# Products of constants in front of nine waits of TensorE

## The chip, the cores and the metric

The kernel runs on one core of one Trainium2 chip, as one program. The time is the device time of one execution in microseconds (us), from the runtime's own measure; the median of three timed runs before the change is 435.57 us (434.67 to 435.61). The profile is of one further execution, which took 433.95 us.

## The reference

Two decoder layers on x of shape (4, 256, 128) in f32, each a chain of three residual steps, each behind a layer norm of x:

```python
x = x + _L0_attn_ref(_layernorm(x), ...)             # Mamba-2: conv, SSD in chunks, gate, rms norm, projection
x = x + _L0_xattn_ref(ctx_1024, _layernorm(x), mask_BxS2_bk0, ...)  # 8 heads of 64, keys of context and latents, q and k l2-normalized
x = x + _L0_ffn_ref(_layernorm(x), ...)              # a recurrent cell of 4 steps over the batch axis, f, i, g gates
x = x + _L1_attn_ref(_layernorm(x), ...)             # causal attention, 16 heads of 8, rope
x = x + _L1_xattn_ref(_layernorm(x), ctx_1024, ctx_1024, ...)       # correlation by FFT, top 5 delays, rolled values
x = x + _L1_ffn_ref(_layernorm(x), ...)              # mixture of 16 experts, top 4, and a shared one
```

The last step, where ten of the added products stand:

```python
h = silu(hin) * vin * combine.T[:, :, None]          # combine: the weights of the 4 chosen experts, else 0
routed = jnp.einsum('eth,ehd->td', h, e_wout)
```

## The kernel before

All data stays in SBUF; a batch of 256 rows is two tiles of 128. TensorE (PE) works through one list of steps written out by hand: `ORDER` for the first layer (the Mamba step, the cross attention and the cell, interleaved over the four batches b), then `LORDER` for the second. VectorE (DVE), ScalarE (ACT) and GpSimd (POOL) go through the same lists with their own part of each step. Each engine issues its instructions in order and waits on semaphores.

PSUM has eight banks. Four are for products that ACT reads, four for those that DVE reads. `act_bank(key)` and `vec_bank(key)` take the next bank in rotation and wait until its reader has freed it (`act_free`, `vec_free`); the product's last instruction then counts `act_full` or `vec_full` up.

The steps that the change touches, and what PE waits for in each:
- `back` (line 597): the products of the Mamba step's weights and values of batch b, lines 602 and 603; waits for `w_ready`, which DVE's multiplication at line 1315 gives.
- `latent` (line 618): two transposes of the normalized rows (line 622); waits for `ln_rows`, DVE's line 1190. The `head` products of line 484 follow.
- `turn` (line 575), by `head_turn`: four transposes (line 499) of a tile's projected heads; s is 2 for queries (they wait for DVE's scaling at line 1258, which waits for POOL's root at line 1603), 1 for keys of the latents (DVE's copy at line 1237), 0 for keys of the context. `sim` (line 635) is the scores behind them.
- `turn3` (line 675): two transposes (line 679) of the normalized rows ahead of the cell's gates (lines 689 and 692).
- `weigh` (line 891): the product of line 894 spreads the expert weights over a block's rows; it waits for DVE's copy of the table that `choice` (line 896) has transposed. p is the half of the batches, c the block of experts (0 to 7). DVE multiplies by it at line 1569. The `up` steps (lines 888 and 890, f32 products of 512 columns, DVE's line 1563 behind them) stand between the weighs, the `down` steps (line 908) behind.

`ident` is the unit matrix and `K["dft"]` a table of cosines and sines, both in the constants tile `w_k`, loaded at the start.

Of the kernel before, what the change touches and what calls it, by code (L numbers as in the profile page):

```python
# [92 lines left out]
def decoder(nc, io):  # L93
    ctx = ExitStack()
    with ctx:
# [27 lines left out]
        ident = K["ident"]  # L123
# [5 lines left out]
        uT = [sb(f"uT{i}", [P, B, S]) for i in range(2)]  # L129
# [304 lines left out]
        def _(pe):  # L434
# [18 lines left out]
            def vec_has(key):  # L453

                pe.wait_ge(vec_free, for_vec.number[key] + 1)

            def rows_turn(k, b):

                pe.wait_ge(ln6_rows if k == 6 else ln_rows, norm_count(k, b))
                t = act_bank(("uT", k, b))  # L460
                for hf in range(2):
                    last = pe.transpose(t[:, hf * P:(hf + 1) * P], urow[ROW[k]][:, 2 * b + hf, :], ident)  # L462
                last.then_inc(act_full, 1)
# [23 lines left out]
            def head_turn(s, tile):  # L487

                u = UNIT[s, tile]
                if s == 2:  # L490
                    pe.wait_ge(query_ready, tile + 1)
                elif s == 1:
                    vec_has(("kr", u))
                else:
                    act_has(("kr", u))
                row, _ = row_of(s, tile)
                t = act_bank(("kT", u))
                for c in range(XC):
                    last = pe.transpose(t[:, c * P:(c + 1) * P], row[:, c * P:(c + 1) * P], ident)
                last.then_inc(act_full, 1)  # L500
# [48 lines left out]
            for kind, b, c in ORDER:  # L549
# [27 lines left out]
                elif kind == "front":  # L577
# [14 lines left out]
                    for hf in range(2):  # L592
# [2 lines left out]
                            last = pe.transpose(t[:, h * P:(h + 1) * P], cum[:, 2 * b + hf, h:h + 1].broadcast_to([P, P]), ident)  # L595
                        last.then_inc(vec_full, 1)
                elif kind == "back":
                    pe.wait_ge(w_ready, b + 1)
                    t = vec_bank(("Y", b))
                    for h in range(MH):  # L600
                        r, at = h % 2 * 64, h // 2 * 256
                        pe.matmul(t[r:r + 64, at:at + 256], xdt[:, b % 2 * 2, h * 64:(h + 1) * 64], eL[:, b % 2, h, 0:256], start=True, stop=False)
                        last = pe.matmul(t[r:r + 64, at + P:at + 256], xdt[:, b % 2 * 2 + 1, h * 64:(h + 1) * 64], eL[:, b % 2, h, 256:384],
                                         start=False, stop=True)
                    last.then_inc(vec_full, 1)
                elif kind == "out":
                    pe.wait_ge(gated, b + 1)
                    t = vec_bank(("out0", b))
                    for hf in range(2):
                        for c in range(2):  # L610
                            pe.matmul(t[:, hf * P:(hf + 1) * P], yg[:, c, hf * P:(hf + 1) * P], ow2[:, c, :], start=(c == 0), stop=(c == 1))
                    pe.wait_ge(ysq_ready, b + 1)
                    for hf in range(2):
                        for c in range(2):
                            last = pe.matmul(t[:, 256 + hf:257 + hf], ysq[:, c, hf * P:(hf + 1) * P], K["ones"][:, 0:1],
                                             start=(c == 0), stop=(c == 1))
                    last.then_inc(vec_full, 1)
                elif kind == "latent":
                    pe.wait_ge(ln_rows, 4 * 2 + b + 1)
                    t = vec_bank(("uT", 2, b))  # L620
                    for hf in range(2):
                        last = pe.transpose(t[:, hf * P:(hf + 1) * P], urow[ROW[2]][:, 2 * b + hf, :], ident)
                    last.then_inc(vec_full, 1)
                elif kind == "sim":

                    n, c = b * XH + h, h // 2
                    act_has(("kT", UNIT[2, 2 * b + 1]))
                    at = b % 2 * S
                    for kt in range(4):
                        if kt % 2 == 0:  # L630
                            banks = [act_bank(("sim", n + r, kt // 2)) for r in range(2)]
                        keys = kc[:, c, b * S + kt * P:b * S + (kt + 1) * P] if kt < 2 else kl[:, c, at + (kt - 2) * P:at + (kt - 1) * P]
                        for r in range(2):
                            rows = slice(64 * r, 64 * r + 64)
                            last = pe.matmul(banks[r][:, kt % 2 * 256:(kt % 2 + 1) * 256], keys[rows, :], qT[rows, c, at:at + S], start=True, stop=True)  # L635
                            if kt % 2 == 1:
                                last.then_inc(act_full, 1)
                elif kind == "den":

                    act_has(("sim", b * XH + 4 * c + 3, 1))  # L640
                    if (b, c) == (0, 0):
                        pe.wait_ge(mask_ready, 1)
                    t = vec_bank(("den", b, c))[:, 0:256]
                    for kt in range(4):
                        weigh = maskf[:, 2 * b + kt:2 * b + kt + 1].broadcast_to([P, 32]) if kt < 2 else K["ones"][:, 0:32]
                        for g in range(4):
                            last = pe.matmul(t[32 * g:32 * g + 32, :], weigh, pT[4 * c + g][:, kt, :], start=(kt == 0), stop=(kt == 3))  # L647
                    last.then_inc(vec_full, 1)
                    act_has(("xv", 1, 2 * b + 1))
                    half_values(b, c, 0)  # L650
                elif kind == "pv":
                    half_values(b, c, 1)
                elif kind == "result":
                    vec_has(("pv", b, 1, 1))
                    t = vec_bank(("out1", b))
                    for qt in range(2):
                        for c in range(XC):
                            last = pe.matmul(t[:, qt * P:(qt + 1) * P], oT[:, c // 2, c % 2, qt * P:(qt + 1) * P], X0["wo"][:, c * P:(c + 1) * P],  # L658
                                             start=(c == 0), stop=(c == XC - 1))
                    last.then_inc(vec_full, 1)  # L660
                elif kind == "corr_rows":
                    if b == "k" and h == 0:
                        pe.wait_ge(c1_in, 16)
                    corr_rows(b, h)
                elif kind == "corr_vo":

                    act_has(("cr", "v", B - 1))
                    corr_vo(b)
                elif kind == "open":

                    for p in range(2):
                        t = act_bank(("h", p))
                        for i in range(2):
                            pe.matmul(t[:, i * 256:(i + 1) * 256], F["wo"], uT[1][:, 2 * p + i, :], start=(i == 0), stop=False, skip_group_check=True)
                elif kind == "turn3":
                    pe.wait_ge(ln_rows, 4 * 3 + b + 1)
                    t = vec_bank(("uT", 3, b))
                    for hf in range(2):
                        last = pe.transpose(t[:, hf * P:(hf + 1) * P], urow[ROW[3]][:, 2 * b + hf, :], ident)
                    last.then_inc(vec_full, 1)  # L680
                elif kind == "gates":

                    if b == 0:
                        pe.wait_ge(f_in, 16)
                    vec_has(("uT", 3, b))
                    fi, g = act_bank(("fi", b)), act_bank(("g", b))
                    gates = ((fi[:, 0:256], "wf"), (fi[:, 256:512], "wi"), (g[:, 0:256], "wc"))
                    for o, w in gates:
                        pe.matmul(o, F[w], uT[1][:, b, :], start=(w != "wi"), stop=False, skip_group_check=True)  # L689
                    pe.wait_ge(cell_ready, b + 1)  # L690
                    for k, (o, w) in enumerate(gates):
                        last = pe.matmul(o, uh[:, k, :], cell[:, b % 2, :], start=False, stop=True, skip_group_check=True)
                    last.then_inc(act_full, 2)
# [56 lines left out]
            for kind, b, i in LORDER:  # L750
# [134 lines left out]
                elif kind == "up":  # L885
# [3 lines left out]
                    t = vec_bank(("vin", p, c))  # L889
                    pe.matmul(t, w3, uT[0][:, 2 * p:2 * p + 2, :], start=True, stop=True).then_inc(vec_full, 1)  # L890
                elif kind == "weigh":
                    vec_has(("cbT", p))
                    t = vec_bank(("cw", p, c))
                    pe.matmul(t, KB["expand"][0:48, c * P:(c + 1) * P], combT[0:48, p * 512:(p + 1) * 512], start=True, stop=True)\
                      .then_inc(vec_full, 1)
                elif kind == "choice":
# [883 lines left out]
```

## Time and profile before

| | |
|---|---|
| median of 3 timed runs | 435.57 us (434.67 to 435.61) |
| profiled execution | 433.95 us |
| its span, first to last instruction | 432.2 us |
| mean granted clock of PE | 0.964 |
| PE busy | 368.3 us (85%), 2866 instructions |
| DVE busy | 256.8 us (59%), 691 instructions |
| ACT busy | 217.9 us (50%), 413 instructions |
| POOL busy | 97.3 us (23%), 150 instructions |

An f32 product shows as two records, an f32 transpose as one. PE's busy time counts a record with its tail, so that neighbours overlap; the distance from start to start is what a product takes. The granted clock is a share of 2.4 GHz: 1.00 is that, 0.50 is 1.2 GHz; a value between is a mixture over the window. The difference of 1.75 us between the span and the execution's time lies before the first and behind the last instruction.

### The profile page before, as it was taken

Reading aid. Unit: us, or ns where it says so; the run is one execution under the profiler, and the core shown is the slowest. Engines: PE = TensorE matmul, PEld = TensorE weight load, DVE = VectorE, ACT = ScalarE, POOL = GpSimd, SP = SyncE. Lnnn points to the kernel's source line nnn. Section 1 sums busy time; section 2 is a strip of 40 time slices with the busy share of each in tenths; the row PEclk is TensorE's granted clock in tenths of the full one; section 3 lists DMA queues with packets and bytes.
Section 4 is the critical chain, followed back from the end, with each engine's and each line's share of the span. In section 5 each row is a group of like instructions: output and inputs, shape, how many; then the busy total and the mean of one; then the engine's idle time right before and its main releaser. Section 6 shows DMA issues by size and latency. Waiting matters only on the chain.

```text
span 432.2 us, 7572 instructions
## 1 busy us (share of the span) xinstructions
PE 368.3 (85%) x2866; PEld 229.3 (53%) x2866; DVE 256.8 (59%) x691; ACT 217.9 (50%) x413; POOL 97.3 (23%) x150
## 2 busy tenths in 40 slices
PE   0887966989898999999985988988898789699997
PEld 0644534656566555656564743445555465346637
DVE  2788766486775645632535458766773555677352
ACT  1487553795746676684612322566665433233120
POOL 3300058322824633160106202200000020010000
PEclk9999888999999999999998998999999989898999
DMA  8300000000004000000004000000000000000000
GB/s 289 134 0 2 0 0 2 1 2 1 2 2 138 11 2 0 2 2 2 2 2 165 0 2 1 0 3 2 2 2 2 1 2 0 0 2 0 26 0 24
DMA packets 4786, 8.90 MB, mean 21 GB/s; under 512 B 400, under 2 KB 3600, under 8 KB 4368
## 3 DMA queue, kind: packets, MB, share of 16 engines
q1 hardware_dynamic: 4752, 8.43, 5.7%
q8 instruction: 23, 0.38, 0.4%
q14 instruction: 11, 0.09, 0.1%
HBM read 7.90 MB, written 0.52 MB: 19 GB/s over the span
## 4 chain that ended last, share of the span: by engine, by line
PE 62%; DVE 19%; ACT 9%; POOL 3%; issue 3%; DMA 2%; SPq 0%; ACTq 0%; DVEq 0%
PE ps L635 5%; PE ps L509 5%; PE ps L908 4%; PE ps L484 4%; PE ps L647 3%; PE ps L888 3%; PE ps L890 3%; PE ps L768 2%; PE ps L553 2%; DMA cx<-in_ctx 2%; ACT regA L1110 2%; PE ps L658 2%; ACT regB L1061 2%; PE ps L472 2%; PE ps L689 2%
## 5 line engine op out<-in xcount | busy, mean ns | idle before, releaser
L1061 ACT ACTIVATE regA<-ps,shift,rnk 128x256 f32<-128x256 f32 x80 | 38.2, 576 | 9.4 <-PE ps L635 9.4
L1603 POOL TENSOR_TENSOR rnk<-ssq,half 128x8 f32<-128x8 f32 x24 | 40.5, 1688 | 2.0
L1588 POOL TENSOR_SCALAR rtmp<-mv 128x2 f32<-128x2 f32 x24 | 5.7, 239 | 141.5 <-DVE mv L1184 141.3
L1110 ACT ACTIVATE regA<-ps 128x768 f32<-128x768 f32 (+1 forms) x42 | 26.3, 657 | 14.9 <-PE ps L782 14.8
L1152 ACT ACTIVATE regA<-ps 128x512 f32<-128x512 f32 x18 | 10.8, 597 | 40.1 <-PE ps L888 40.1
L1462 DVE TENSOR_REDUCE regA<-ps 128x2 f32<-128x512 f32 (+1 forms) x37 | 22.7, 615 | 13.1 <-PE ps L778 13.1
L939 ACT ACTIVATE regA<-ps 128x256 f32<-128x256 f32 (+2 forms) x44 | 20.8, 501 | 15.3 <-PE ps L806 9.9
L768 PE MATMUL ps<-regA 128*128 128x256 bf16 x128 | 20.8, 275 | 5.9 <-ACT regA L939 3.2
L1061 ACT ACTIVATE regB<-ps,shift,rnk 128x256 f32<-128x256 f32 x48 | 23.3, 576 | 2.9 <-PE ps L635 2.8
L1190 DVE TENSOR_SCALAR urow<-x,mv,rstd 128x128 f32<-128x128 f32 x48 | 15.0, 397 | 12.0 <-POOL rstd L1628 6.3
L1563 DVE TENSOR_TENSOR regA<-regA,ps 128x512 f32<-128x512 f32 x18 | 12.4, 686 | 16.1 <-PE ps L890 15.8
L939 ACT ACTIVATE regB<-ps 128x512 f32<-128x512 f32 (+1 forms) x25 | 12.1, 498 | 17.9 <-PE ps L535 8.6
L888 PE MATMUL ps<-uT,regB 128*128 128x512 f32 x36 | 21.1, 669 | 0.0
L462 PE MATMUL ps<-w_k,urow 128*128 128x128 f32 x40 | 8.6, 330 | 13.1 <-DVE urow L1190 12.5
L890 PE MATMUL ps<-uT,regB 128*128 128x512 f32 x36 | 19.4, 621 | 0.0
L1362 DVE RECIPROCAL regA<-ps 128x256 f32<-128x256 f32 x8 | 14.0, 1746 | 8.8 <-PE ps L647 8.8
L635 PE MATMUL ps<-regA 64*128 64x256 f32 x128 | 17.1, 384 | 2.2 <-ACT regB L965 1.5
L484 PE MATMUL ps<-w_x,uT 128*128 128x512 f32 x32 | 17.2, 669 | 1.7 <-DVE uT L1356 1.7
L635 PE MATMUL ps<-regA,regB 64*128 64x256 f32 x128 | 18.1, 402 | 0.0
L908 PEld LDWEIGHTS ps<-regB,regA 128*128 128x128 f32 x144 | 16.7, 193 | 2.0 <-issue 1.3
L1198 DVE TENSOR_TENSOR x<-x,ps 128x256 f32<-128x256 f32 x16 | 6.6, 414 | 18.5 <-PE ps L908 9.5
L1589 POOL TENSOR_TENSOR rstd<-rtmp,half 128x2 f32<-128x2 f32 x24 | 17.1, 714 | 2.0
(298 smaller groups left out, 919.7 us busy)
## 6 DMA issues: line engine op xcount, KB each, us to landing
regB<-in_e SPq DMA_DIRECT2D x1, 1736.0 KB, 7.2
w_x<-in_xw SPq DMA_DIRECT2D x1, 1219.0 KB, 11.0
w_k<-in_k SPq DMA_DIRECT2D x1, 1157.0 KB, 6.5
regA<-in_h SPq DMA_DIRECT2D x1, 544.0 KB, 6.5
w_m<-in_m SPq DMA_DIRECT2D x1, 530.0 KB, 7.3
w_f<-in_f SPq DMA_DIRECT2D x1, 514.5 KB, 9.1
x<-in_x SPq DMA_DIRECT2D x1, 512.0 KB, 4.2
cx<-in_ctx SPq DMA_DIRECT2D x1, 512.0 KB, 8.6
```

The lines of the kernel that those rows point to most:

```text
L484: pe.matmul(t, (uT[0] if s else cnT)[:, tile // 2, tile % 2 * P:(tile % 2 + 1) * P], w, start=True, stop=True)\
L509: last = pe.matmul(t[32 * g:32 * g + 32, :], of[:, at:at + 32], pT[4 * c + g][:, kt, :], start=(kt == 0), stop=(kt == 3))
L635: last = pe.matmul(banks[r][:, kt % 2 * 256:(kt % 2 + 1) * 256], keys[rows, :], qT[rows, c, at:at + S], start=True, stop=True)
L768: pe.matmul(t[:, at:at + 2 * P].rearrange("p (m k) -> p m k", m=2), KB["ident"], KB[name].unsqueeze(1).broadcast_to([P, 2, P]), start=True ...
L888: pe.matmul(t, w1, uT[0][:, 2 * p:2 * p + 2, :], start=True, stop=True).then_inc(act_full, 1)
L890: pe.matmul(t, w3, uT[0][:, 2 * p:2 * p + 2, :], start=True, stop=True).then_inc(vec_full, 1)
L908: last = pe.matmul(t[:, hf * P:(hf + 1) * P], hid[:, k, at:at + P], G["w_out"][:, k * P:(k + 1) * P], start=(k == 8), stop=(k == 7))
L939: act.activation(dst, src, ACT.Copy, scale=scale).then_inc(act_free, 1)
L1061: last = act.activation(pT[n % XH][:, 2 * v + kt, :], scores[:, kt, :], ACT.Exp, bias=shift[:, 1:2], scale=rnk[:, v, 2 * b + kt, n % XH:n ...
L1110: act.activation(pT1[:, (b - 4) % 3, g:g + of.stop - of.start, :], scores[:, :, 0:3 * P], ACT.Exp, scale=1.0 / 11.3125)\
L1462: vec.tensor_reduce(mx[:, b, 1, i, heads], scores[:, :, 0:S], AX.X, ALU.max)
L1603: pool.tensor_tensor(rnk[:, s, tile, :], ssq[:, s, tile, :], half[:, 0:XH], ALU.pow).then_inc(rnk_ready, 1)
```

## The change

A helper `spin(t, n)` issues n products of constants, `ident` by 512 columns of `dft`, into the bank t of the product that comes next. It is called in front of a wait: 6 products at `back` of batch 0, 4 at `latent` of batch 0, 2 at each of the four turns of queries and of latent keys of the first batch (tiles 0 and 1), 7 at `turn3` of batch 3, and 5 at the first `weigh` of each half p. That is nine places and 35 products. The bank is now taken ahead of the wait, so that its own wait comes first. Each real product starts afresh (`start=True`) and overwrites what was put there. Nobody reads the products of constants, and no other engine's instructions change.

```diff
--- before.py
+++ after.py
@@ -454,6 +454,11 @@
 
                 pe.wait_ge(vec_free, for_vec.number[key] + 1)
 
+            def spin(t, n):
+
+                for _ in range(n):
+                    pe.matmul(t, ident, K["dft"][:, 0:512], start=True, stop=True)
+
             def rows_turn(k, b):
 
                 pe.wait_ge(ln6_rows if k == 6 else ln_rows, norm_count(k, b))
@@ -487,14 +492,18 @@
             def head_turn(s, tile):
 
                 u = UNIT[s, tile]
+                t = act_bank(("kT", u))
                 if s == 2:
+                    if tile < 2:
+                        spin(t, 2)
                     pe.wait_ge(query_ready, tile + 1)
                 elif s == 1:
+                    if tile < 2:
+                        spin(t, 2)
                     vec_has(("kr", u))
                 else:
                     act_has(("kr", u))
                 row, _ = row_of(s, tile)
-                t = act_bank(("kT", u))
                 for c in range(XC):
                     last = pe.transpose(t[:, c * P:(c + 1) * P], row[:, c * P:(c + 1) * P], ident)
                 last.then_inc(act_full, 1)
@@ -595,8 +604,10 @@
                             last = pe.transpose(t[:, h * P:(h + 1) * P], cum[:, 2 * b + hf, h:h + 1].broadcast_to([P, P]), ident)
                         last.then_inc(vec_full, 1)
                 elif kind == "back":
+                    t = vec_bank(("Y", b))
+                    if b == 0:
+                        spin(t, 6)
                     pe.wait_ge(w_ready, b + 1)
-                    t = vec_bank(("Y", b))
                     for h in range(MH):
                         r, at = h % 2 * 64, h // 2 * 256
                         pe.matmul(t[r:r + 64, at:at + 256], xdt[:, b % 2 * 2, h * 64:(h + 1) * 64], eL[:, b % 2, h, 0:256], start=True, stop=False)
@@ -616,8 +627,10 @@
                                              start=(c == 0), stop=(c == 1))
                     last.then_inc(vec_full, 1)
                 elif kind == "latent":
+                    t = vec_bank(("uT", 2, b))
+                    if b == 0:
+                        spin(t, 4)
                     pe.wait_ge(ln_rows, 4 * 2 + b + 1)
-                    t = vec_bank(("uT", 2, b))
                     for hf in range(2):
                         last = pe.transpose(t[:, hf * P:(hf + 1) * P], urow[ROW[2]][:, 2 * b + hf, :], ident)
                     last.then_inc(vec_full, 1)
@@ -673,8 +686,10 @@
                         for i in range(2):
                             pe.matmul(t[:, i * 256:(i + 1) * 256], F["wo"], uT[1][:, 2 * p + i, :], start=(i == 0), stop=False, skip_group_check=True)
                 elif kind == "turn3":
+                    t = vec_bank(("uT", 3, b))
+                    if b == 3:
+                        spin(t, 7)
                     pe.wait_ge(ln_rows, 4 * 3 + b + 1)
-                    t = vec_bank(("uT", 3, b))
                     for hf in range(2):
                         last = pe.transpose(t[:, hf * P:(hf + 1) * P], urow[ROW[3]][:, 2 * b + hf, :], ident)
                     last.then_inc(vec_full, 1)
@@ -889,8 +904,10 @@
                     t = vec_bank(("vin", p, c))
                     pe.matmul(t, w3, uT[0][:, 2 * p:2 * p + 2, :], start=True, stop=True).then_inc(vec_full, 1)
                 elif kind == "weigh":
+                    t = vec_bank(("cw", p, c))
+                    if c == 0:
+                        spin(t, 5)
                     vec_has(("cbT", p))
-                    t = vec_bank(("cw", p, c))
                     pe.matmul(t, KB["expand"][0:48, c * P:(c + 1) * P], combT[0:48, p * 512:(p + 1) * 512], start=True, stop=True)\
                       .then_inc(vec_full, 1)
                 elif kind == "choice":
```

PE's instructions around the turns of the first batch, before: line 595 is the last of the step ahead of `latent`, 622 the latent transposes, 484 the heads, 499 the turns.

```order
L595 MATMUL ps<-w_k,regA 128x128 x8
L622 MATMUL ps<-w_k,urow 128x128 x2
L484 MATMUL ps<-w_x,uT 128x512 x4
L499 MATMUL ps<-w_k,urow 128x128 x8
L499 MATMUL ps<-w_k,regB 128x128 x8
L602 MATMUL ps<-regA,cx 64x256
```

And in the changed kernel, where line 460 is the product of constants (595 has become 604, 622 635, 484 489, 499 508, 602 613):

```order
L604 MATMUL ps<-w_k,regA 128x128 x8
L460 MATMUL ps<-w_k 128x512 x4
L635 MATMUL ps<-w_k,urow 128x128 x2
L489 MATMUL ps<-w_x,uT 128x512 x4
L460 MATMUL ps<-w_k 128x512 x2
L508 MATMUL ps<-w_k,urow 128x128 x4
L460 MATMUL ps<-w_k 128x512 x2
L508 MATMUL ps<-w_k,urow 128x128 x4
L460 MATMUL ps<-w_k 128x512 x2
L508 MATMUL ps<-w_k,regB 128x128 x4
L460 MATMUL ps<-w_k 128x512 x2
L508 MATMUL ps<-w_k,regB 128x128 x4
```

Each turn of four transposes now has two products of 512 columns in front of it, and the latent transposes have four. Nothing else has moved.

PE's instructions around the first `weigh` of the second half, before (888 and 890 are the pair of an `up` step, 900 `choice`, 894 `weigh`):

```order
L890 MATMUL ps<-uT,regB 128x512
L900 MATMUL ps<-regA 48x128 x4
L888 MATMUL ps<-uT,regB 128x512
L890 MATMUL ps<-uT,regB 128x512
L894 MATMUL ps<-regA 128x512
L888 MATMUL ps<-uT,regB 128x512
```

And in the changed kernel (903 and 905, 917, 911):

```order
L905 MATMUL ps<-uT,regB 128x512
L917 MATMUL ps<-regA 48x128 x4
L903 MATMUL ps<-uT,regB 128x512
L905 MATMUL ps<-uT,regB 128x512
L460 MATMUL ps<-w_k 128x512 x5
L911 MATMUL ps<-regA 128x512
L903 MATMUL ps<-uT,regB 128x512
```

The five products stand between an `up` pair and the weigh, and every product behind stands behind them.

## Rows read from the trace of the kernel before

**Rows 1.** The page: busy time of the engines; PE and its clock in 40 slices.
```profile
PE 368.3 (85%) x2866; PEld 229.3 (53%) x2866; DVE 256.8 (59%) x691; ACT 217.9 (50%) x413; POOL 97.3 (23%) x150
...
PE   0887966989898999999985988988898789699997
...
PEclk9999888999999999999998998999999989898999
```

**Rows 2.** PE's waits over the whole span: who, for whom, us, times, longest.
```profile
PE ps L855 <- DVE w_m L1501: 5.0, 2, 3.9
PE ps L679 <- DVE urow L1190: 4.4, 1, 4.4
```

**Rows 3.** The same view, 364 to 432.2 us.
```profile
PE ps L894 <- DVE regA L1569: 0.4, 2, 0.2
```

**Rows 4.** Windows: start:end, us, busy PE, PEld, DVE, ACT, POOL, clock, DMA.
```profile
44.10:47.00 2.90, 2.90 (x17) 1.93 (x17) 2.09 (x3) 0.00 (x0) 0.00 (x0) 0.50 0.00 0
...
60.20:66.20 6.00, 5.40 (x8) 2.01 (x8) 3.30 (x6) 1.27 (x3) 3.04 (x4) 0.72 0.00 0
66.20:74.90 8.70, 5.48 (x34) 3.72 (x34) 4.70 (x6) 3.56 (x6) 6.96 (x7) 0.80 0.01 2
...
235.40:239.60 4.20, 4.17 (x13) 3.47 (x14) 0.00 (x0) 0.00 (x0) 3.72 (x5) 0.65 0.00 0
...
388.50:396.00 7.50, 7.08 (x28) 3.86 (x28) 4.86 (x9) 4.04 (x6) 0.00 (x0) 0.77 0.00 0
...
409.08:421.10 12.02, 11.99 (x30) 4.06 (x29) 7.18 (x12) 2.98 (x5) 0.00 (x0) 1.00 0.00 0
```

**Rows 5.** PE's timeline, 398 to 428 us: start, us, engine, line; two products.
```profile
399.28 1.02 PE L888 MATMUL ps<-uT,regB 128*128 128x512 f32 x2
400.14 1.02 PE L890 MATMUL ps<-uT,regB 128*128 128x512 f32 x2
```

**Rows 6.** The same view, 36 to 60 us.
```profile
39.24 1.02 PE L472 MATMUL ps<-w_x,cnT 128*128 128x512 f32 x2
44.10 1.13 PE L602 MATMUL ps<-regA,cx 128*64 128x256 f32 x4 [3.84 <-DVE regA L1315]
...
46.91 1.24 PE L553 MATMUL ps<-uT,w_m 128*128 128x512 f32 x2
```

**Rows 7.** The same view, 125.3 to 128 us: the block at full clock, and what follows.
```profile
125.38 0.66 PE L602 MATMUL ps<-regA,cx 128*64 128x256 f32 x4
...
126.88 1.14 PE L635 MATMUL ps<-regA,regB 64*128 64x256 f32 x8
```

**Rows 8.** The same view, 54 to 76 us.
```profile
55.16 1.04 PE L595 MATMUL ps<-w_k,regA 128*128 128x128 f32 x8
59.15 0.44 PE L622 MATMUL ps<-w_k,urow 128*128 128x128 f32 x2 [2.95 <-DVE urow L1190]
60.22 5.40 PE L484 MATMUL ps<-w_x,uT 128*128 128x512 f32 x8 [0.64 <-DVE uT L1356]
...
71.33 1.11 PE L499 MATMUL ps<-w_k,regB 128*128 128x128 f32 x4 [1.59 <-DVE regB L1258]
...
74.87 1.13 PE L635 MATMUL ps<-regA,regB 64*128 64x256 f32 x8
```

**Rows 9.** The same view, 222 to 244 us.
```profile
234.47 0.44 PE L679 MATMUL ps<-w_k,urow 128*128 128x128 f32 x2 [4.36 <-DVE urow L1190]
235.43 2.93 PE L689 MATMUL ps<-uT,w_f 128*128 128x256 f32 x6 [0.52 <-DVE uT L1395]
...
239.54 1.05 PE L527 MATMUL ps<-regA,regB 128*128 128x128 f32 x8
```

**Rows 10.** The same view, 384 to 410 us: the first weigh of each half.
```profile
385.59 0.39 PE L894 MATMUL ps<-regA 48*128 48x512 bf16 x1
...
409.08 0.39 PE L894 MATMUL ps<-regA 48*128 48x512 bf16 x1
```

**Rows 11.** DVE's waits, 385 to 425 us.
```profile
DVE regA L1563 <- PE ps L890: 11.0, 10, 2.6
```

## The prediction

> **What bounds the kernel now.** I read the page first: TensorE (PE) is busy for 368.3 of 432.2 us, the next engine for 256.8, and the granted clock is under full in only a few slices [rows 1]. So PE is the engine to save time on, and time added to it counts wherever it has no wait. Next came PE's own waits, longest first: the products at line 855 (5.0 us in two waits), the transposes at line 679 (4.4) [rows 2], the products at line 602 (3.84), the transposes at line 622 (2.95) [rows 6, 8]. The product at line 894, which the change also touches, waits 0.4 us in total in the last 68 us, and for VectorE (DVE) [rows 3]. Last came the windows around the touched places. After three of the long waits PE works at half clock: 0.50 at 44.1 to 47.0, 0.72 at 60.2 to 66.2, 0.80 at 66.2 to 74.9, 0.65 at 235.4 to 239.6 [rows 4]. These are what extra work in the waits could give back. From 409.08 to 421.10 PE is busy 11.99 of 12.02 us at full clock, with DVE at 7.2: nothing is to be given back there.
>
> **Price of one extra product.** It is an f32 product 128x128 by 128x512, shown as two records. Two such products stand back to back at 399.28 and 400.14, at full clock: 0.86 us each [rows 5]. They hang on constants alone, so nothing delays them, and PE takes its instructions in order, so everything behind them waits until they are done. There are 35, in 9 places: 30.1 us of PE work. What counts is by how much each place's products outlast the wait they stand in.
>
> The Trainium skill, Perfetto Trace Analysis, section Engine Utilization, gives the array 307.2 G elements/s, "÷2 for FP32_LOW_HIGH". An estimate by that page is 0.43 us for such a product, and the sum of the last places below would be 4.3 instead of 8.6 us. The row shows the same form of product at 0.86 us, so the row decides.
>
> **Place A, "back" of the first batch, 6 products.** PE is free about 40.1 (line 472 starts its two records at 39.24, 0.86 us of array time) and waits until 44.10 [rows 6]. Six products take 5.16, to 45.25: 1.15 late. The products of lines 602 and 603 then took 2.81 us (44.10 to 46.91) at clock 0.50; the same block takes 1.50 at full clock (125.38 to 126.88) [rows 7]. If the clock is kept, 1.31 come back. Net -0.15.
>
> **Places B, "latent" and the four head turns, 4 + 2 + 2 + 2 + 2 products.** PE ends line 595 about 56.1 and waits 2.95 us until 59.15 [rows 8]. Four products take 3.44; with the -0.15 of A they end near 59.4, so the transposes and all behind them come some 0.3 late, the head products (60.22 before) at 60.5. These four are 3.44 us at full clock: to 63.95. Then come four times two products and one turn of four transposes, 1.72 + 0.43 each (eight transposes of line 595 are 1.04 shown with the tail): 8.6 us, to 72.55. DVE's and POOL's rows for the last turn were there at 71.33 with the heads half a clock slower; with faster heads they come about a microsecond sooner, so PE itself is the late one through all four turns, each turn's two products being longer than what is left of the wait. The block of lines 602 and 603 takes 1.50, so the scores of line 635 start at 74.05; before it was 74.87 [rows 8]. Net for A and B together: -0.8. Bounds: with the clock back and no lateness at most -4.7 (1.3 of A, 0.28 of 6.0 us and 0.20 of 8.7 us [rows 4], 1.7 each); if the clock isn't kept, +3.1 (see the rivals). I take -0.8, since both halves are counted from rows. From there up to 220 us PE has few gaps (its digits in [rows 1], 10.8 us each), so this carries.
>
> **Place C, "turn3" of the last batch, 7 products.** PE is free at 230.1 (4.36 us idle before 234.47). Seven products take 6.02, to 236.0: 1.5 late. In the work from 235.43 to 239.54 the clock was 0.65 over 4.2 us, which is 1.5 us to get back [rows 4, 9]. Net +0.1; bounds -1.5 and +1.5.
>
> **Places D, the first "weigh" of either half, 5 + 5 products.** Ahead of the first, at 385.59, and of the second, at 409.08, PE has no wait [rows 10]: its only waits in this stretch are for line 1569 [rows 3], not for the transposed table that the place is named after. So there is no hole to fill. Each adds 5 x 0.86 = 4.3 us ahead of everything behind it. What is queued: the product of line 894, then the pairs of lines 888 and 890, and DVE's multiplication of the first weigh (line 1569), which stands in DVE's order ahead of the normalized rows that the transposes of line 462 need. All of it moves by the same 4.3, since the pattern behind repeats itself. In the second half DVE waits for PE already (11.0 us in ten waits for line 890 [rows 11]), so DVE and ACT only wait more; the store at the end hangs on the last PE product. Sum +8.6. Bounds: less 0.4 if the waits of line 894 vanish, and less 1.7 if the stretch at half clock at 388.5 to 396.0 (0.77 of 7.5 us) does not come again, so +6.5; above, +8.6 plus 1.7 if one more such stretch falls on busy PE. I take 8.6: the rows before either place show full occupation, and the low-activity piece behind the first place (short bf16 products, transposes) is unchanged.
>
> **Sum.** -0.8 + 0.1 + 8.6 = +7.9 us. The profiled execution took 433.95 us (span 432.2 and 1.75 around it), so 441.85 on that scale. The median of the three timed runs is 435.57, 1.6 above it, so the forecast for a median is 443.5 us. Nothing else changes: banks are taken a little earlier, but the four-bank rotation has them free at those points, and no DMA is moved.
>
> The Trainium skill, TensorE: Matmul & The Clock Gate, section HAM oscillation — how this bites in real kernels, says that pauses between bursts drop the clock and each next burst pays for it. By that rule the filled waits at A, B and C give back about 6.2 us (1.3 + 1.7 + 1.7 + 1.5, the half-clock shares above) and the sum would be +2.4. The trace agrees that the clock falls behind these waits [rows 4]; it also shows that the products put in are longer than the waits, which takes back most of it. One of the longest single waits, 3.9 of the 5.0 us at line 855, gets none [rows 2].
>
> **Rivals.**
> 1. More is recovered: the half-clock stretches elsewhere fall more kindly once everything is moved, or the one near 392 disappears. For it: that stretch is worth 1.7 us and sits right behind a piece with little work; a few tenths at A and B may shift more. Against: five such stretches lie where the change puts nothing. About +5.3: 440.9.
> 2. The clock isn't kept by these products (the stationary matrix is mostly zeros). Then the lateness stays without the return: A +1.15; B: heads as slow as before, 5.3 instead of 3.44, and 8.6 for the turns, and 2.5 for the block, 2.0 late; C +1.5; D 8.6. Sum +13.2: 448.8. Against: f32 products of the same size run at full clock elsewhere, and nothing in the rows suggests that values matter.
> 3. Not slower: at D, PE's products would have to lie beside something that is the real limit, DVE's chain of multiplications (lines 1563 and 1569). It decides once at least 3.9 of each 4.3 us are covered. Then D is under 0.8 and the sum about 0: 435.6, or 434.9 when all is covered. Against: PE 11.99 of 12.02 us busy with DVE at 7.2.
> 4. A product of constants costs one record of 0.43 us and not two: D 4.3, and at A to C the products end inside the waits, so that up to 2 us come back: +2.3 to +4.3, about 438.8. Against: the form is that of lines 888 and 890, two records each.
>
> **How the numbers follow.** Forecast 0.63, rival 1 0.17, rival 2 0.13, rival 3 0.04, rival 4 0.03. The forecast's own spread is about 2 us: the bounds of D (-2.1, +1.7) and of C (±1.5) and the stretches of half clock, which need not fall on the same work in each execution. The range 440.3 to 446.2 takes in the forecast and most of rival 1, and leaves out rivals 2 to 4. Measured against 0.2% (0.9 us), about what a measurement of this kernel can tell from no change: only rival 3 is not slower; split, faster 0.02, same 0.03, slower 0.95.
>
> **What would show it.** In the profile after: 70 records of the new product at 0.43 each; clock 1.0 over lines 602 and 603 of the first two batches, the heads and the gates of the last batch; their start late by 1.1, 0.3 and 1.5 us, and the first scores about 0.8 early. PE without idle time around both first weighs, the second weigh 4.3 us further from the transposes ahead of it than now, DVE idle there. Wrong it would be if PE showed a wait behind the spun products at D, if a clock of 0.5 stood behind A, B or C, or if the end moved by much less than the 8.6 of D while PE's busy time rose by 30.

## The result and the profile after

| | before | after |
|---|---|---|
| median of timed runs | 435.59 us (434.67 to 435.77, 4) | 443.13 us (442.53 to 443.22, 4) |
| profiled execution | 433.95 us | 443.22 us |
| span | 432.2 us | 441.4 us |
| mean granted clock of PE | 0.964 | 0.977 |

The ratio is 1.0182, 95% interval 1.016 to 1.0204: 7.5 us slower, where 7.9 were forecast. The clock is higher and the kernel slower. The page of the changed kernel, to be laid beside [rows 1]: PE's line, then PE and its clock in 40 slices.

```profile
PE 392.4 (89%) x2936; PEld 240.8 (55%) x2936; DVE 257.0 (58%) x691; ACT 218.0 (49%) x413; POOL 97.3 (22%) x150
...
PE   0889999899898998999989979889887896999997
...
PEclk9999999999999999999999998999999888988999
```

PE is busy for 24.1 us more. The 70 records of the new products (35 products, line 460), all of one length, with nothing that they waited for:

```profile
L460 PE MATMUL ps<-w_k x70: 591/593/595, 39.7 to 417.8; 128*128 128x512 f32 x70
```

Now the places in the order of time. PE's timeline of the changed kernel at `back`, beside [rows 6]: start, length, engine and line.

```profile
39.75 5.31 PE L460 MATMUL ps<-w_k 128*128 128x512 f32 x12
44.99 0.66 PE L613 MATMUL ps<-regA,cx 128*64 128x256 f32 x4
...
46.49 1.13 PE L562 MATMUL ps<-uT,w_m 128*128 128x512 f32 x2
```

Six products (40.1 in the prediction, here from 39.75, since all stands 0.35 us earlier than in the other trace). The block of lines 613 and 614 takes 1.50 us, from 44.99 to 46.49, where it took 2.81. At `latent` and the turns, beside [rows 8]:

```profile
55.54 3.60 PE L460 MATMUL ps<-w_k 128*128 128x512 f32 x8
58.97 0.38 PE L635 MATMUL ps<-w_k,urow 128*128 128x128 f32 x2
59.99 3.70 PE L489 MATMUL ps<-w_x,uT 128*128 128x512 f32 x8 [0.64 <-DVE uT L1373]
...
73.75 1.14 PE L648 MATMUL ps<-regA,regB 64*128 64x256 f32 x8
```

The scores start at 73.75, before at 74.87. At `turn3`, beside [rows 9]:

```profile
229.02 6.17 PE L460 MATMUL ps<-w_k 128*128 128x512 f32 x14
235.03 0.38 PE L694 MATMUL ps<-w_k,urow 128*128 128x128 f32 x2
235.93 1.56 PE L704 MATMUL ps<-uT,w_f 128*128 128x256 f32 x6 [0.52 <-DVE uT L1412]
...
238.62 1.05 PE L536 MATMUL ps<-regA,regB 128*128 128x128 f32 x8
```

The transposes come at 235.03, before at 234.47, and line 536 at 238.62, before at 239.54. The windows of the changed kernel (start:end, us, busy PE, PEld, DVE, ACT, POOL, clock, DMA), beside [rows 4]: the first four are the places that were at 0.50, 0.72, 0.80 and 0.65.

```profile
44.90:46.50 1.60, 1.60 (x18) 1.17 (x17) 0.98 (x2) 0.00 (x0) 0.00 (x0) 1.00 0.00 0
59.90:65.20 5.30, 5.21 (x12) 2.33 (x13) 3.81 (x7) 1.74 (x3) 3.38 (x3) 1.00 0.00 0
65.20:73.75 8.55, 8.55 (x46) 4.97 (x44) 4.23 (x6) 3.26 (x6) 6.80 (x7) 1.00 0.01 2
235.90:238.70 2.80, 2.77 (x13) 2.46 (x14) 0.00 (x0) 0.00 (x0) 2.28 (x4) 1.00 0.02 6
...
394.66:401.48 6.82, 6.82 (x22) 4.75 (x22) 3.60 (x13) 2.10 (x3) 0.00 (x0) 0.50 0.01 2
418.30:430.30 12.00, 12.00 (x29) 4.06 (x28) 6.54 (x11) 2.98 (x5) 0.00 (x0) 1.00 0.00 0
413.90:418.30 4.40, 4.40 (x11) 1.72 (x9) 0.69 (x1) 0.00 (x0) 0.00 (x0) 1.00 0.00 0
```

All four are at 1.00. The fifth is new: 6.82 us at half clock behind the first weigh, with PE busy through all of it. The last two are the pieces behind the second weigh, PE as full as before, and the second five products, in which DVE did 0.69 us of work. At the two weighs PE's timeline reads, beside [rows 10]:

```profile
383.73 1.02 PE L905 MATMUL ps<-uT,regB 128*128 128x512 f32 x2
384.59 4.46 PE L460 MATMUL ps<-w_k 128*128 128x512 f32 x10
388.98 0.39 PE L911 MATMUL ps<-regA 48*128 48x512 bf16 x1
...
394.17 1.47 PE L897 MATMUL ps<-regB,uT 128*128 128x16 f32 x8
395.48 2.06 PE L903 MATMUL ps<-uT,regB 128*128 128x512 f32 x2
...
404.23 1.02 PE L903 MATMUL ps<-uT,regB 128*128 128x512 f32 x2
...
413.93 4.46 PE L460 MATMUL ps<-w_k 128*128 128x512 f32 x10
418.32 0.39 PE L911 MATMUL ps<-regA 48*128 48x512 bf16 x1
```

The same two steps in the kernel before, ahead of its first weigh and behind it:

```profile
384.63 1.02 PE L890 MATMUL ps<-uT,regB 128*128 128x512 f32 x2
...
391.77 1.92 PE L888 MATMUL ps<-uT,regB 128*128 128x512 f32 x2
```

At 383.73 the changed kernel is 0.90 us ahead (384.63 before). Its first weigh is 3.39 behind (388.98 against 385.59), so the five products took 4.29. The `up` step at 395.48 is 3.71 behind (391.77 before), the next one at 404.23 is 4.95 behind (399.28 before, [rows 5]): the longer half clock. The second weigh is 9.24 behind (418.32 against 409.08), so 4.29 again. The end is 9.2 behind: 0.90 gained early, 8.58 for the ten products, 1.56 for the longer half clock. DVE's waits from 384 to 432 us show who stood still, beside [rows 11]:

```profile
DVE regA L1580 <- PE ps L905: 12.4, 11, 3.1
DVE regA L1586 <- PE ps L911: 7.8, 2, 3.9
```

### The profile page after: what moved, and what is told of

It reads as the page before. It is cut to its first block, busy times and chain, and to the rows that moved or that the text cites. A ratio compares the mean times of both kernels' runs of the same rounds, so it can differ in the third digit from the quotient of the medians.

```text
span 441.4 us, 7703 instructions
## 1 busy us (share of the span) xinstructions
PE 392.4 (89%) x2936; PEld 240.8 (55%) x2936; DVE 257.0 (58%) x691; ACT 218.0 (49%) x413; POOL 97.3 (22%) x150
## 4 chain that ended last, share of the span: by engine, by line
PE 70%; DVE 14%; ACT 8%; issue 3%; DMA 2%; POOL 2%; SPq 0%; ACTq 0%; DVEq 0%
PE ps L460 7%; PE ps L648 5%; PE ps L518 5%; PE ps L925 4%; PE ps L489 4%; PE ps L660 3%; PE ps L903 3%; PE ps L905 3%; PE ps L562 3%; PE ps L477 2%; PE ps L783 2%; DMA cx<-in_ctx 2%; PE ps L508 2%; ACT regA L1127 2%; PE ps L671 2%
## 5 line engine op out<-in xcount | busy, mean ns | idle before, releaser
L460 PE MATMUL ps<-w_k 128*128 128x512 f32 x70 | 31.5, 593 | 0.0
L1580 DVE TENSOR_TENSOR regA<-regA,ps 128x512 f32<-128x512 f32 x18 | 12.4, 688 | 17.5 <-PE ps L905 17.1
L956 ACT ACTIVATE regB<-ps 128x512 f32<-128x512 f32 (+1 forms) x25 | 12.1, 498 | 17.9 <-PE ps L544 8.6
L460 PEld LDWEIGHTS ps<-w_k 128*128 128x128 f32 x70 | 12.9, 190 | 14.3 <-issue 14.1
L467 PE MATMUL ps<-w_k,urow 128*128 128x128 f32 x40 | 8.4, 324 | 13.0 <-DVE urow L1207 12.4
L925 PEld LDWEIGHTS ps<-regB,regA 128*128 128x128 f32 x144 | 17.8, 204 | 2.0 <-issue 1.5
L925 PE MATMUL ps<-regB,regA 128*128 128x128 f32 x144 | 17.9, 288 | 0.0
```

The source lines that it names most:

```text
L460: pe.matmul(t, ident, K["dft"][:, 0:512], start=True, stop=True)
L925: last = pe.matmul(t[:, hf * P:(hf + 1) * P], hid[:, k, at:at + P], G["w_out"][:, k * P:(k + 1) * P], start=(k == 8), stop=(k == 7))
L956: act.activation(dst, src, ACT.Copy, scale=scale).then_inc(act_free, 1)
```

## The experiments

Twelve runs follow, ten of other kernels and one more of either kernel compared here, in three groups; a run's ratio is to the runs of before on the same chip (16, 19 and 19 of them, medians 435.3, 435.6 and 435.32).

**The kernel before once more** (no edit).

> The kernel before once more, unchanged, for a second profile. Theory (the two weigh places cost their full 8.6 us, and the rest of the profiled difference of 9.2 us is a matter of which work the half clock falls on): the span is 432 to 434 us, and if a span near 434 comes, a second stretch of clock 0.50 stands behind the one near 392. Rival (the profiled execution of before was typical, and the change itself brings the extra stretch near 398): the span is 432.2 again with one stretch near 392. Time 435.6 us either way.

434.6 us, ratio 0.999 (0.9969 to 1.0012), span 432.4. So the rival's span came, but not its reason. The executions of the same kernel come in two kinds, each with its clock:

```
span 432.2 to 432.6 us: clock 0.961 to 0.964   (6 of 16 executions of before)
span 433.4 to 434.7 us: clock 0.953 to 0.957   (10 of 16)
```

The profiled execution that the prediction was worked out from (432.2, 0.964) is of the shorter kind, and the median lies in the longer one. This second profile is of the shorter kind too, so none of this kernel's longer executions was profiled. Windows of this second profile, at `turn3` and behind the first weigh:

```profile
234.70:241.50 6.80, 6.28 (x18) 5.10 (x18) 0.42 (x1) 0.65 (x2) 4.32 (x5) 0.50 0.00 0
391.00:395.00 4.00, 3.58 (x17) 1.94 (x16) 3.75 (x7) 3.01 (x5) 0.00 (x0) 1.00 0.00 0
```

At `turn3` the half clock lasts 6.80 us, where [rows 4] came from an execution with 3.4; behind the first weigh there is none at all, where that one had 3.4. The stretches fall differently from one execution to the next, on the same code.

**All but the weighs.**

```diff
                 elif kind == "weigh":
                     t = vec_bank(("cw", p, c))
-                    if c == 0:
-                        spin(t, 5)
                     vec_has(("cbT", p))
```

> The changed kernel without the 5 + 5 products at the two first weighs; the other 25 stay. Theory: the whole loss sits at the weighs and the others give back 0.9 us net, so 434.7 us, 0.998 of before. Rival (all added products cost something, the early ones too): above 436. In the profile, clock 1.00 from 44 to 74 and from 235 to 239, and the scores of the first batch start at 73.75.

432.81 us, ratio 0.9934 (0.9912 to 0.9955): 2.5 us less than before, not 0.9. The rival is out. The clock is 1.00 at the early places and the scores start at 73.68, as expected. The step from this kernel to the changed one is 10.3 us, not 8.6 (9.8 by the changed kernel's second run below, on another chip). Its windows behind the first weigh:

```profile
390.80:394.20 3.40, 3.40 (x6) 1.32 (x6) 0.99 (x2) 2.10 (x3) 0.00 (x0) 0.50 0.00 0
394.20:397.60 3.40, 3.40 (x32) 3.40 (x31) 3.02 (x20) 0.00 (x0) 0.00 (x0) 1.00 0.02 5
```

**The first weigh alone, and the second alone.** All other products left out, and in front of them:

```diff
-                    if c == 0:
+                    if (p, c) == (0, 0):   # the other kernel: (1, 0)
                         spin(t, 5)
```

> The kernel before with only the 5 products at the first weigh of the first half. Theory: PE has no wait there, so the full 4.3 us come on top, 439.9 us, and not less by the 0.4 us of waits behind it. Rival (the later waits for VectorE take part of it up): 437 to 439. Second rival: the products move the half clock so that 1 to 2 us more are lost, 441.

441.94 us, ratio 1.0145 (1.0111 to 1.0178): +6.6 (4.8 to 7.7 us). The second rival came nearest. Part of the 6.6 is the kind of execution: this kernel's profile (span 440.3) has 6.8 us of half clock at `back` and at the heads, as the profile with the banks first below (span 434.7), and against that one it is 5.6 longer: 4.3 and some 1.3 for the longer half clock behind the weigh.

> The kernel before with only the 5 products at the first weigh of the second half. Theory: PE is busy throughout and nothing behind can absorb it, so 4.3 us, 439.9 us. Rival (VectorE's multiplications are the limit of this stage): under 437.

440.07 us, ratio 1.0116 (1.0082 to 1.0149): +4.8, with 4.3 inside the interval (3.6 to 6.5 us). PE's timeline around its second weigh shows the products without a gap on either side, 4.38 us from their start to the weigh:

```profile
408.87 1.02 PE L895 MATMUL ps<-uT,regB 128*128 128x512 f32 x2
409.73 4.46 PE L460 MATMUL ps<-w_k 128*128 128x512 f32 x10
414.11 0.39 PE L901 MATMUL ps<-regA 48*128 48x512 bf16 x1
```

The kernel with the first weigh's products shows in its windows what the sum of 4.3 left out:

```profile
397.70:401.10 3.40, 3.40 (x10) 2.24 (x10) 1.68 (x3) 1.73 (x3) 0.00 (x0) 0.51 0.00 0
401.10:404.50 3.40, 3.40 (x13) 2.49 (x12) 1.81 (x8) 0.38 (x1) 0.00 (x0) 0.50 0.00 0
```

Half clock for both pieces, 6.8 us. Without these products (the two windows of the kernel without weigh products, above) the second piece ran at full clock.

**The changed kernel once more** (no edit).

> The changed kernel once more, unchanged. The two weigh places cost 10.3 us and not 8.6: in its profile and in that of the kernel with the first of them alone, the half clock behind the first weigh lasts 6.8 us and not 3.4. Theory (where the half clock falls is a matter of the execution, and these two were unlucky): some of the new executions have spans near 439.5, and the profile may show 3.4 us. Rival (the added products bring the longer stretch every time): all spans stay at 440.7 to 441.4 and the new profile shows 6.8 us again.

442.64 us, ratio 1.0152 (1.012 to 1.0183). Four executions: spans 439.8, 440.4, 441.3 and 441.3 at clocks 0.981, 0.980, 0.977 and 0.977. The profiled one was of the longer kind (6.8 us again). So the theory's first half holds, with spans down to 439.8: the longer stretch doesn't come each time, or is made up for elsewhere. But it stood in all three profiles with the products at the first weigh and in none of the eleven profiles without. Whether the products make it likelier stays open; no execution of the short kind was profiled.

**Only the banks ahead of the waits**, no product at all.

```diff
                 elif kind == "back":
                     t = vec_bank(("Y", b))
-                    if b == 0:
-                        spin(t, 6)
                     pe.wait_ge(w_ready, b + 1)
...
```

> The changed kernel with all 35 products left out, only the banks taken ahead of the waits. All theories: no difference from before, 435.3 us, half clock at the same places. If it were off by more than 1 us, the order of the waits itself would matter.

436.18 us, ratio 1.001 (0.9991 to 1.0029): the order of the waits costs nothing. This profile is of an execution of the longer kind (span 434.7), and shows where the time is: half clock for 6.8 us at `back` and again at the heads.

```profile
43.00:46.40 3.40, 2.38 (x15) 1.82 (x16) 3.03 (x4) 0.33 (x1) 0.00 (x0) 0.50 0.02 5
46.40:49.80 3.40, 3.40 (x9) 1.52 (x7) 1.56 (x3) 1.26 (x2) 0.00 (x0) 0.50 0.00 0
60.00:63.40 3.40, 2.27 (x4) 1.13 (x5) 0.90 (x3) 1.34 (x1) 1.94 (x2) 0.50 0.00 0
63.40:66.80 3.40, 3.40 (x5) 1.35 (x4) 1.87 (x3) 1.09 (x2) 0.00 (x0) 0.50 0.00 0
```

**One early place at a time.** `spin` only at `back`; only at `latent` and the turns; only at `turn3`; the other calls left out.

> Only the 6 products at back of batch 0. By the prediction's sum -0.15 us. Theory: 435.3 us. Rival (as for turn3, the half clock there lasts 6.8 us in some executions): 434 to 434.8.

434.79 us, ratio 0.9986 (0.9962 to 1.001): -0.5 us, not told from nothing by the interval, nor from either expectation.

> Only the products at latent and at the four turns (4 + 2 + 2 + 2 + 2). Theory: of the 2.5 us that the kernel without weigh products gained on before, this place gives its part by clock 1.00 from 60 to 74: 434.5 us. Rival (the saving comes from back and turn3 alone and the turns cost): above 436.

433.73 us, ratio 0.9965 (0.9945 to 0.9986): -1.9 us against the median of its group (435.6), -0.6 to -2.4 by the interval. The rival is out. By the medians this is the place that brings most; its interval overlaps that of `back` alone (-1.7 to +0.4).

> Only the 7 products at turn3 of batch 3. By the prediction's sum they cost 0.1 us net in the profiled execution (1.5 late, 1.4 back). Theory: 435.5 us, no difference that can be told. Rival (in other executions the half clock there lasts longer, as in the second profile of before, 6.8 us, so that more is saved): 434 to 434.8.

435.98 us, ratio 1.0015 (0.9996 to 1.0033): no saving, and the rival is out. In the changed kernel's trace the seven products outlast the wait by as much as the clock gives back, and this median says no more.

**Products that fit the waits.** None at the weighs and at the turns of latent keys, the others fewer:

```diff
-                        spin(t, 2)       # turns of queries
+                        spin(t, 1)
...
-                        spin(t, 6)       # back
+                        spin(t, 5)
...
-                        spin(t, 4)       # latent
+                        spin(t, 3)
...
-                        spin(t, 7)       # turn3
+                        spin(t, 5)
```

> No products at the weighs, and the others made to fit the waits that the trace shows: 5 at back, 3 at latent, none at the two turns of latent keys, 1 at each of the two turns of queries, 5 at turn3. Theory (what is lost early is only lateness, and fewer products keep the clock as well): the late starts go, about 1.5 us at the turns and 1.5 at turn3 against the kernel without weigh products (432.8), so 430 us, and the clock is 1.00 in the same places. Rival (the long fill is what keeps the clock): half clock comes back at one or more of the places, 433 to 434.5.

428.37 us, ratio 0.9839 (0.9805 to 0.9874). 4.4 us below the kernel without weigh products, more than the 3 expected: from trace to trace the gain is 0.9 at `back` (one product less, which the sum left out), 1.9 at `latent` and the turns and 1.4 at `turn3`. PE's timeline at `back` and at `turn3`:

```profile
39.24 4.45 PE L460 MATMUL ps<-w_k 128*128 128x512 f32 x10
43.62 0.66 PE L611 MATMUL ps<-regA,cx 128*64 128x256 f32 x4
```

```profile
225.75 4.46 PE L460 MATMUL ps<-w_k 128*128 128x512 f32 x10
230.28 0.44 PE L692 MATMUL ps<-w_k,urow 128*128 128x128 f32 x2
```

Most of the lateness is gone. At the latent transposes and at the turns PE waits for DVE again, 0.4 to 1.1 us each, and the clock stays at 1.00; at `back` the five products still outlast a wait of 4.0 us by some 0.3. At `turn3` the transposes stand at 230.28, which is 4.75 earlier than in the changed kernel, with the gates behind them still at full clock. Its four executions are 426.5 to 426.9 us in span.

**And two waits of the second layer that were left out.** The first is the longest single one but for 11.6 us ahead of PE's first instruction.

```diff
                 elif kind == "delays":
                     t = vec_bank(("corr", p))
+                    if p == 1:
+                        spin(t, 4)
                     pe.wait_ge(prod_ready, p + 1)
```

> The fitted kernel with 4 more products in front of the wait of the delays step of the second half (the longest wait left, 3.9 us ahead of a stretch at half clock). Theory: the products end inside the wait, the stretch near 371 is gone, and 1.5 us come back: 428.5 us. Rival (behind this wait VectorE is the limit, not PE): no more than 0.5 us against fitted.

426.21 us, ratio 0.9779 (0.9733 to 0.9825), 2.2 us below the last one, so the rival is out. The stretch of half clock near 371 (366 in the fitted trace) is gone, but the one near 350 lasts 6.8 us in this profile, 3.4 in that. The recorded 428.5 counted from a higher guess for the fitted kernel. The executions fall in two pairs, spans of 423.2 and of 425.6 and 425.8.

```diff
                 elif kind == "mix":
-                    pe.wait_ge(mbd_ready, p + 1)
                     t = act_bank(("mix", p))
+                    if p == 0:
+                        spin(t, 2)
+                    pe.wait_ge(mbd_ready, p + 1)
```

> The kernel with fitted products and 4 at delays, and 2 more in front of the mix step's wait of the first half (2.1 us at 343, ahead of a stretch at half clock). Theory: that stretch goes too, and about 1 us comes back against 426.2: 425 us. Rival (PE is not the limit there): 426.2 again.

423.24 us, ratio 0.9728 (0.9694 to 0.9763): 12 us below the kernel before and 20 below the changed one. It is 3.0 below the last one, where 1 was expected, and the mix step doesn't account for all of it: in this profile the half clock near 260 and behind the first weigh (386), 3.4 us each in the last one, is absent too, though no product stands there. Why is not shown. Its page: PE is busy for 6 us more than before, and only one slice has a clock under 0.9.

```profile
PE 374.3 (89%) x2908; PEld 229.8 (55%) x2908; DVE 256.4 (61%) x691; ACT 217.8 (52%) x413; POOL 97.3 (23%) x150
...
PEclk9999999999999999999999999999999998999999
```

The four products in front of the delays end before the data come, with 0.35 us of wait left, so they delay nothing:

```profile
359.67 3.60 PE L460 MATMUL ps<-w_k 128*128 128x512 f32 x8
363.62 0.70 PE L870 MATMUL ps<-w_k,w_m 128*128 128x256 f32 x2 [0.35 <-DVE w_m L1518]
```

## Why the prediction was right, and where it was not

The time fell in the range and 0.4 us from the forecast, but by luck: two terms of the sum were each too small by 1.7 us or so, in opposite directions, and cancelled.

- **The list of waits**: it says "longest first" and leaves out the longest, which changes nothing in the sum (6.0 us at the turns, line 499, are missing too):

```profile
PE ps L462 <- DVE urow L1190: 12.5, 3, 11.6
```


- **The price of a product** (0.86 us): right, 4.29 for five at both weighs. The estimate from the Trainium skill (Perfetto Trace Analysis, Engine Utilization), 0.43 us, is out, as is rival 4.
- **Place A**: the shift was right. Lateness and return nearly cancel: 46.49 at the end of the block, before 46.91, with everything 0.35 early in this trace, so -0.07 against the -0.15 forecast.
- **Place B**: right in its mechanism. PE itself is the late one through the four turns (no wait stands at them in the timeline). The scores start 1.12 us early, 0.8 were forecast; 0.35 of it is the earlier start.
- **Place C**: +0.1 forecast. Ahead of the wait (line 518 before, 527 after) the changed kernel is 0.94 ahead, behind it (line 536, before 527) 0.92, so +0.02; and alone the place changes nothing that can be told. The line ahead of the wait, before and after:

```profile
226.38 3.74 PE L518 MATMUL ps<-regA,cT 128*128 128x128 f32 x32
225.44 3.74 PE L527 MATMUL ps<-regA,cT 128*128 128x128 f32 x32
```

- **The sum of the early places, -0.7**: near for the profiled execution (0.90 ahead at 383.73, 0.35 of it from ahead of the first place), too small for the median, where it is -2.5 (the kernel without weigh products; -2.0 to -3.8 by its interval). The step that failed is the one that puts the median 1.6 us above the profiled execution, taken as an offset that both kernels have. It was an execution of the shorter kind, and both profiles of that kind have 3.4 us of half clock at `back` and at the heads. The profile of the longer kind (banks first) has 6.8 at both, and with the products there is none at either. That the longer executions of the kernel before are of this sort is read from that neighbour, not from a profile of their own. The changed kernel's profiled execution has no such offset (443.22 against a median of 443.13).
- **Place D, +8.6**: the mechanism was right: no wait in front of the weighs, nothing behind them that absorbs it. The two groups of products took 8.58 us in the trace. The term was mis-sized: it measured 10.3 (443.13 - 432.81), because the half clock behind the first weigh lasted 6.8 us instead of 3.4, which is 1.56 between the weighs (4.95 - 3.39). That was the upper bound (+1.7), which I named and set aside because the low-activity piece behind the first place is unchanged. The piece is unchanged; where the half clock falls on it isn't. In the changed kernel's profile the stretch began at 394.66, 0.8 us before the products of 16 columns (line 897) had ended, and before at 391.92, behind them.
- **The rule of the clock gate** (the Trainium skill, TensorE: Matmul & The Clock Gate, HAM oscillation — how this bites in real kernels): its pauses that drop the clock are these waits, and the trace agrees: with them filled the clock is 1.00 at all four stretches. The fitted kernels show the size once the products hardly outlast the waits: 7.2 us at places A to C alone, 12.1 with two waits more. The estimate in the prediction was 6.2 for A to C.
- **Rivals**: 2 (values matter, the clock isn't kept) is out by the four windows at 1.00, with a stationary matrix that is mostly zeros. 3 (VectorE is the limit at D) is out: DVE waited 12.4 us for line 905 and 7.8 for line 911. 1 holds in its first half (more is recovered early, 1.8 us) and fails in its second: the stretch near 392 became longer.

## What to carry to other kernels

Products of constants can pay only in front of a real wait with work behind it that runs at half clock, and what outlasts the wait is taken off the gain: the same idea cost 1.8% with 35 products in nine places and gave 2.7% with 21 in seven. Count the wait in units of the product (0.86 us here), do not go past it, and look in the trace whether the engine waits at all where the product is put. And where executions of one kernel come in kinds with different granted clocks, find out of which kind the profiled one is before a sum is set on it.

## What was not expected of the hardware

The same code had half clock at one place for 0 or 3.4 us (behind the first weigh), at another for 3.4 or 6.8 us (`turn3`), from execution to execution, and its span ranged from 432.1 to 434.9 us at clocks from 0.964 to 0.953. With seven waits filled the clock was 0.996 and three of four executions lay within 0.3 us of span (421.3 to 421.6; the fourth 423.3 at 0.988). Fewer products kept the clock as well as more did: at `back` five instead of six, at `turn3` five instead of seven, and at the turns of queries one instead of two.

One stretch of half clock is missing from the granted clock. The windows print 1.00 for the first 23 us, but the same product took twice as long at 20.4 us as at 24.4, here in the kernel before:

```profile
20.44 1.91 PE L553 MATMUL ps<-uT,w_m 128*128 128x512 f32 x2
24.44 1.02 PE L553 MATMUL ps<-uT,w_m 128*128 128x512 f32 x2
```

The last kernel's trace shows the same (1.92 and 1.02), behind the wait of 11.6 us ahead of PE's first instruction. So 0.964 and 0.996 both leave out the longest stretch of half clock in these kernels, PE's work from 11.6 us to somewhere between 20 and 24. Where it ends differs between executions: at 22.79 the changed kernel's trace has this product at 1.02 already, the trace of before at 23.00 still at 1.17, which goes with the 0.35 us by which the changed kernel is early ahead of the first place. No run put products in front of that first wait, and what they would bring is open.
